# Layer-1 attention: the probabilities' distance to the scores, the route of the maxima's rows, and the loads

**Profile.** How to read it: one execution, slowest core, us unless ns; L and a number is a source line. 1 busy time by engine, 2 the same in 40 slices (tenths; PEclk the granted TensorE clock), 3 DMA queues, 4 the chain that set the end, 5 groups by cost and what they waited for, 6 DMA issues and landing times. The chain is left out here.

```text
span 2325.5 us, 30775 instructions
## 1 busy us (share of the span) xinstructions
PE 1755.6 (75%) x7445; PEld 1023.6 (44%) x7446; DVE 1052.9 (45%) x2661; ACT 718.2 (31%) x1505; POOL 573.4 (25%) x671
## 2 busy tenths in 40 slices
PE   7995597677497276766676677635099999999998
PEld 4664365444254022222222122424066666666665
DVE  4557688333277355545555454434222222222222
ACT  2221253344255044444444345201022222222222
POOL 0002153677510000000000000234322323323232
PEclk9995598555599588878888888766599999999999
DMA  3005100567589323222322321498312212121121
GB/s 122 27 10 204 57 0 1 142 159 157 130 284 324 101 69 89 85 73 86 98 73 75 97 75 55 126 78 93 14 27 30 31 29 32 30 30 30 29 32 26
DMA packets 170866, 187.71 MB, mean 81 GB/s; under 512 B 30145, under 2 KB 145762, under 8 KB 169794
## 3 DMA queue, kind: packets, MB, share of 16 engines
q1 hardware_dynamic: 142370, 149.45, 24.8%
q0 software_dynamic: 27456, 37.31, 9.7%
q10 hardware_dynamic: 992, 0.40, 0.1%
HBM read 117.62 MB, written 67.86 MB: 80 GB/s over the span
## 5 line engine op out<-in xcount | busy, mean ns | idle before, releaser
L1673 DVE TENSOR_REDUCE t_nm<-t_ps 128x1 f32<-128x512 f32 x512 | 326.3, 684 | 299.9 <-PE t_ps L1551 297.0
L1623 ACT ACTIVATE t_pr<-t_ps 128x512 f32<-128x512 f32 x512 | 276.9, 600 | 383.2 <-PE t_ps L1561 382.2
L1561 PE MATMUL t_ps<-t_qs,t_ks 108*128 108x512 bf16 x512 | 224.3, 442 | 205.5 <-DMA t_qs<-t_mT 203.8
L2288 PE MATMUL d_ps<-W,d_xT 128*128 x1136 | 369.4, 468 | 1.2 <-ACT d_xT L2340 1.2
L2379 DVE SCALAR_TENSOR_TENSOR d_a<-d_th,d_ps 128x352 f32<-128x352 f32 x142 | 74.0, 521 | 468.5 <-ACT d_th L2349 364.7
L2288 PEld LDWEIGHTS d_ps<-W,d_xT 128*128 128x128 f32 x1136 | 206.0, 191 | 116.4 <-issue 27.0
L1551 PE MATMUL t_ps<-t_ks,t_qs 96*128 96x512 bf16 x512 | 226.2, 445 | 34.3 <-DMA t_va<-v_heads 27.5
L2327 PE MATMUL d_ps<-W,d_bT 128*128 (+1 forms) x852 | 215.0, 394 | 3.7 <-issue 2.0
L1561 PEld LDWEIGHTS t_ps<-t_qs,t_ks 108*128 108x128 bf16 x512 | 55.2, 109 | 274.1 <-DMA t_qs<-t_mT 150.8
L2242 POOL DMA_INDIRECT d_xg<-rows,d_idx x71 | 69.6, 980 | 421.0 <-DMA d_idx<-slots 388.8
L2327 PEld LDWEIGHTS d_ps<-W,d_bT 128*128 128x128 f32 (+1 forms) x852 | 150.0, 189 | 51.9 <-issue 35.2
(11 more groups left out here) (249 smaller groups left out, 2604.5 us busy)
## 6 DMA issues: line engine op xcount, KB each, us to landing
e_w<-in_w SPq DMA_DIRECT2D x128, 128.0 KB, 2.8
qk<-p_part SPq DMA_DIRECT2D x48, 256.0 KB, 3.5
acc<-b_zero SPq DMA_DIRECT2D x8, 1024.0 KB, 10.6
p_acc<-acc SPq DMA_DIRECT2D x16, 512.0 KB, 6.9
v_heads<-p_v SPq DMA_DIRECT2D x8, 1024.0 KB, 5.7
t_va<-v_heads SPq DMA_DIRECT2D x32, 256.0 KB
t_qs<-qk SPq DMA_DIRECT2D x32, 192.0 KB
t_ks<-qk SPq DMA_DIRECT2D x32, 192.0 KB
```

The lines of the kernel that those rows point to most:

```text
L1561: pe.matmul(ps[:, NBANK + x % NBANK, :], ks[g][0:KS + MR, j, b * P:(b + 1) * P], qs[g][0:KS + MR, j, :], start=True, stop=True).then_inc(z ...
L1623: act.activation(pr[:, x % NPR, :], ps[:, NBANK + x % NBANK, :], ACT.Exp, scale=float(HD) ** -0.5)\
L1673: dve.tensor_reduce(nm[g % 2][:, x:x + 1], ps[:, x % NBANK, :], AX.X, ALU.max, negate=True)\
L2288: last = pe.matmul(ps[:, HB + 2 * half + w, 0:HH], xT[u][:, d, :], m.W[:, bass.ds(off + ((w * DT + d) * H2 + half * HH), HH)], start=(d == ...
```

**Starting point.**

| | before |
|---|---|
| median of 3 runs | 2336.24 us |
| profiled execution, its own time beside its span | span 2325.5 us; the runs took 2335.87 to 2338.15 us |
| PE, DVE, ACT, POOL busy over the span | 75%, 45%, 31%, 25% |
| layer-1 attention, from first matmul to end | 772.7 to about 1464 us |
| first and last of the 512 probability scores (L1561) start | 811.3 and 1459.1 us |
| in 772.5 to 1464: PE, DVE, ACT, POOL busy | 474.82, 360.01, 294.24, 58.11 us of 691.50 |
| mean granted TensorE clock there; DMA share | 0.81; 0.27 |

**Task.**

```python
def _L1_xattn_ref(xq, xk, xv, Wq, bq, Wk, bk, Wv, bv, Wo):
    B, N, _ = xq.shape            # xq is (8, 512, 256)
    M = xk.shape[1]               # 512
    scale = HEAD_DIM ** (-0.5)    # 16 heads of 16
    q = (xq @ Wq.T + bq).reshape(B, N, HEADS, HEAD_DIM).transpose(0, 2, 1, 3)
    k = (xk @ Wk.T + bk).reshape(B, M, HEADS, HEAD_DIM).transpose(0, 2, 1, 3)
    v = (xv @ Wv.T + bv).reshape(B, M, HEADS, HEAD_DIM).transpose(0, 2, 1, 3)
    scores = jnp.einsum('bhnd,bhmd->bhnm', q, k) * scale
    weights = jax.nn.softmax(scores, axis=-1)
    out = jnp.einsum('bhnm,bhmd->bhnd', weights, v)
    out = out.transpose(0, 2, 1, 3).reshape(B, N, EMBED)
    return out @ Wo.T
```

**Modification.** The probabilities move from 6 steps to `2 * CT` = 8 steps behind the scores, the product with v from 7 to 9 steps. The copy out of PSUM to `mT` goes from VectorE to ScalarE, between two exponentials. GpSimd copies the 12 rows of `mT` into the four heads' rows with four copies of 12x512 bf16 in place of the spread DMA, and the probability scores wait for each head's copy by itself. The load of v has a semaphore of its own and is issued apart from the loads of q and k. VectorE writes out group k-3, where it had written out group k-2. The diff, cut to its core:

```diff
-    LAG_T, LAG_O = 6, 7
+    LAG_T, LAG_O = 2 * CT, 2 * CT + 1
...
             def part(k, g, turn, live):      # sync
-                if live[1]:
-                    sp.wait_ge(mT_out, k)
-                    sp.dma_start(qs[(g - 1) % NB][KS:KS + MR, :, :],
-                                 mT[KS:KS + MR, :].unsqueeze(1).to_broadcast([MR, HG, S])).then_inc(mT_spread, 16)
                 if live[0]:
-                    weights(turn - 1, g)
+                    weights(turn(0), g)
+                if live[3] and not (isinstance(k, int) and k + 1 >= GROUPS):
+                    sp.wait_ge(o_done, k - 2)
+                    load_v((g + 1) % NB, turn(1))
                 if live[2] and not (isinstance(k, int) and k + 2 >= GROUPS):
-                    sp.wait_ge(o_done, k - 1)
-                    load((g + 2) % NB, n + 1)
+                    sp.wait_ge(z_done, STEPS * (k - 1))
+                    load_qk((g + 2) % NB, turn(2))
...
+            def spread(k, g):                # gpsimd
+                pool.wait_ge(mT_out, k + 1)
+                apart(m, pool)
+                for j in range(HG):
+                    pool.tensor_copy(qs[g][KS:KS + MR, j, :], mT[KS:KS + MR, :]).then_inc(mT_spread, 1)
+                pool.wait_ge(mT_spread, HG * (k + 1))
+
+            def part(k, g, turn, live):      # gpsimd
+                if live[1]:
+                    cuts(k - 1, (g - 1) % 2)
+                    spread(k - 1, (g - 1) % NB)
+                if live[3]:
+                    gg = (g - 3) % NB
+                    pool.wait_ge(att_done, k - 2)
...
             def maxima_scores(k, turn, g, b, j):          # tensor
-                    pe.wait_ge(k_in[g], 16 * 4 * turn)
+                    pe.wait_ge(k_in[g], 16 * 3 * (turn + 1))
             def probability_scores(k, g, b, j):
-                if b == 0 and j == 0:
+                if b == 0:
...
-                    pe.wait_ge(mT_spread, 16 * (k + 1))
+                    pe.wait_ge(mT_spread, HG * k + j + 1)
-            def times_v(k, g, b):
+            def times_v(k, turn, g, b):
                 if b == 0:
+                    pe.wait_ge(v_in[g], 16 * (turn + 1))
...
-                    if b == 0 and live[1]:
+                    if b == 1 and live[1]:
                         maxima_rows(k - 1, (g - 1) % NB)
-                    if b == CT - 1 and live[2]:
-                        sums_rows(k - 2, (g - 2) % NB)
+                    if b == CT - 1 and live[3]:
+                        sums_rows(k - 3, (g - 3) % NB)
...
+            def maxima_parts_out(k):          # scalar; vector before
+                act.wait_ge(mT_done, k + 1)
+                at_least(act, mT_spread, HG * k)
+                act.activation(mT[KS:KS + MR, :], ps[KS:KS + MR, X, 0:S // 2].bitcast(BF16), ACT.Copy).then_inc(mT_out, 1)
...
                     for j in range(HG):
+                        if live[back]:
+                            probability(k - back, (g - back) % NB, tb, j)
+                        if b == 2 and j == 0 and live[1]:
+                            maxima_parts_out(k - 1)
```

More of the change, by code:

```diff
@@ L1385, in attention_1 @@
     NPR = 8
-    LAG_T, LAG_O = 6, 7
+    LAG_T, LAG_O = 2 * CT, 2 * CT + 1
+    HEAD = 5
     STEPS = CT * HG
@@ L1414, in attention_1 @@
         k_in = [sem(f"t_k_in{g}") for g in range(NB)]
+        v_in = [sem(f"t_v_in{g}") for g in range(NB)]
         s_done = sem("t_s_done")
@@ L1430, in attention_1, with parts @@
         block = ctx.enter_context(nc.Block())
-        def parts(eng, part, last=GROUPS + 2):
+        def parts(eng, part):
             def whole(k):
[L1437 to L1440, removed]
+                part(k, k % NB, lambda d: (k + d) // NB, tuple(d <= k < GROUPS + d for d in range(4)))
+            for k in range(HEAD):
+                whole(k)
+            with eng.Fori(0, GROUPS // NB - 2) as i:
                 for w in range(NB):
-                    part(NB * i + 2 + w, i + (2 + w) // NB + 1, (2 + w) % NB, i, (True, True, True))
-            for k in range(GROUPS - 2, last):
+                    part(NB * i + HEAD + w, (HEAD + w) % NB, lambda d, w=w: i + (HEAD + w + d) // NB, (True, True, True, True))
+            for k in range(GROUPS - 2 * NB + HEAD, GROUPS + 3):
                 whole(k)
@@ L1452, in _, with load_qk @@
         def _(sp):
-            def load(g, n):
+            def load_qk(g, n):
                 def rows(a, c, parts):
@@ L1465, in load, with load_v @@
                     r += parts * HD
+            def load_v(g, n):
                 src = m.v.rearrange("(b t p) (g e) -> p b g t e", p=P, t=CT, g=NGRP)
                 sp.dma_start(va[g][:, :, :], src[:, bass.ds(n, 1), g].rearrange("p a t e -> p (a t) e"))\
-                  .then_inc(k_in[g], 16)
+                  .then_inc(v_in[g], 16)
             for g in range(NB):
-                load(g, 0)
+                load_qk(g, 0)
+                load_v(g, 0)
             def weights(e, piece):
@@ L1485, in weights @@
                 sp.dma_start(dst, src).then_inc(m.w_in, 16)
-            def part(k, turn, g, n, live):
-                if live[1]:
-                    sp.wait_ge(mT_out, k)
-                    sp.dma_start(qs[(g - 1) % NB][KS:KS + MR, :, :],
-                                 mT[KS:KS + MR, :].unsqueeze(1).to_broadcast([MR, HG, S])).then_inc(mT_spread, 16)
+            def part(k, g, turn, live):
                 if live[0]:
-                    weights(turn - 1, g)
+                    weights(turn(0), g)
+                if live[3] and not (isinstance(k, int) and k + 1 >= GROUPS):
+                    sp.wait_ge(o_done, k - 2)
+                    load_v((g + 1) % NB, turn(1))
                 if live[2] and not (isinstance(k, int) and k + 2 >= GROUPS):
-                    sp.wait_ge(o_done, k - 1)
-                    load((g + 2) % NB, n + 1)
+                    sp.wait_ge(z_done, STEPS * (k - 1))
+                    load_qk((g + 2) % NB, turn(2))
             assert GROUPS == NB * E1
-            parts(sp, part, GROUPS + 1)
+            parts(sp, part)
         @block.gpsimd
@@ L1510, in _ @@
                                    base=-c, pattern=[[-PARTS, HG]], channel_multiplier=1).then_inc(preset, 1)
[L1512 to L1517, removed]
-                    apart(m, pool)
[L1519 to L1537, removed]
@@ new lines, in cuts @@
+            def cuts(k, u):
+                pool.wait_ge(max_done, STEPS * (k + 1))
+                at_least(pool, mT_done, k - 1)
+                apart(m, pool)
+                pool.tensor_copy(n3[u][:, :, 0], nm[u][:, :]).then_inc(cut, 1)
+                pool.wait_ge(cut, 5 * k + 1)
+                pool.tensor_tensor(nr[0][:, :], nm[u][:, :], n3[u][:, :, 0], ALU.subtract).then_inc(cut, 1)
+                pool.wait_ge(cut, 5 * k + 2)
+                apart(m, pool)
+                pool.tensor_copy(n3[u][:, :, 1], nr[0][:, :]).then_inc(cut, 1)
+                pool.wait_ge(cut, 5 * k + 3)
+                pool.tensor_tensor(nr[1][:, :], nr[0][:, :], n3[u][:, :, 1], ALU.subtract).then_inc(cut, 1)
+                pool.wait_ge(cut, 5 * k + 4)
+                apart(m, pool)
+                pool.tensor_copy(n3[u][:, :, 2], nr[1][:, :]).then_inc(cut, 1)
@@ new lines, in spread, with part @@
+            def spread(k, g):
+                pool.wait_ge(mT_out, k + 1)
+                apart(m, pool)
+                for j in range(HG):
+                    pool.tensor_copy(qs[g][KS:KS + MR, j, :], mT[KS:KS + MR, :]).then_inc(mT_spread, 1)
+                pool.wait_ge(mT_spread, HG * (k + 1))
+            def part(k, g, turn, live):
+                if live[1]:
[4 more added lines that the diff above has]
+                    pool.wait_ge(att_done, k - 2)
+                    apart(m, pool)
+                    rows = m.att[bass.ds(turn(-3) * S, S), gg * HG * HD:(gg + 1) * HG * HD]
+                    pool.dma_start(rows.rearrange("(t p) w -> p t w", p=P), att[gg % 2][:, :, :])\
+                        .then_inc(att_stored[gg % 2], 16)
@@ L1546, in maxima_scores @@
                 if b == 0 and j == 0:
-                    pe.wait_ge(q_in[g], 16 * 3 * turn)
-                    pe.wait_ge(k_in[g], 16 * 4 * turn)
+                    pe.wait_ge(q_in[g], 16 * 3 * (turn + 1))
+                    pe.wait_ge(k_in[g], 16 * 3 * (turn + 1))
                 x = HG * b + j
@@ L1554, in probability_scores @@
             def probability_scores(k, g, b, j):
-                if b == 0 and j == 0:
-                    if isinstance(k, int) and k < NB:
+                if b == 0:
+                    if j == 0 and isinstance(k, int) and k < NB:
                         pe.wait_ge(picked, k + 1)
-                    pe.wait_ge(mT_spread, 16 * (k + 1))
+                    pe.wait_ge(mT_spread, HG * k + j + 1)
                 x = HG * b + j
@@ L1578, in maxima_rows @@
                 pe.wait_ge(cut, 5 * k + 5)
-                at_least(pe, att_done, k - 1)
+                at_least(pe, att_done, k - 2)
```

(52 more changed lines are left out.)

**Predicted.** It took a DMA round trip, not an engine, to limit layer-1 attention. Without it, 32 groups at 12.7 us from 800 us end near 1206 instead of 1459, giving 2083 us; it predicted 2085, range 2050 to 2145.

**Outcome.** Change in run time: -9.4%.

The changed kernel takes 2117.45 us (median of 4 runs, 2111.49 to 2119.34), the kernel before in the same comparison 2336.05 us: the ratio is 0.9064, 95% interval 0.9044 to 0.9085, so 219 us or 9.4% less. The profiled execution of after has a span of 2109.5 us and belongs to the lowest of its runs, 2111.49 us.

What follows compares the result with a forecast made beforehand.

Steps and rivals of the forecast that it cites:

- The stop vanishes, by the copy and by two more steps: Layer-1 attention: each group's wait for the spread maxima, 203.8 us in all, goes once the DMA leaves the chain.
- Four GpSimd copies take 2 to 2.5 us: Spreading the maxima: four copies of 512, estimated from 1024 elements in 1.04 us, with some 6 us of room.
- The second pass starts near 800 us: First probability scores: they begin at 800 us, as the first wait for the spread, to 811.3 us, goes.
- Without the stop a group takes 12.7 us, three undisturbed steps of 3.17 us and one more: Attention groups: TensorE with its two consumers sets the pace; three steps took 9.51 us, so 12.7 us a group.
- The forecast's sum: Whole kernel: 32 groups at 12.7 us from 800 us end near 1206 instead of 1459, about 253 less, or 2083 us.
- If q and k are released too late, a group takes 14 to 15 us and the kernel 2125 to 2155 us: Loads of q and k: released after the second pass, one group ahead of use, perhaps too short; 2125 to 2155 us.
- At 21 us a group the kernel would be slower, about 2360 us: Group starts: late q and k, with the clock low, cost more than the old wait; about 2360 us; slower 0.03.
- a round trip by DMA: Spread of the maxima: DMA issued at 1111.92 us, its score started at 1121.07, after 7.52 us of idleness.

**Why the prediction was right, and which of its terms was off.**

The prediction was 2085 us in a range of 2050 to 2145; the kernel took 2117.45, against 2336.05 before. It missed its own figure by 32 us, and the range held because it reached as far as a pace of nearly 15 us a group. The main cause of the gain is the one it named. In every group the second-pass scores had stopped for the DMA that spreads the maxima's rows, 203.8 us over 32 groups, with TensorE's clock falling in the stops; after the change they wait 2.6 us, TensorE's mean granted clock in the steady part goes from 0.82 to 0.95, and a group takes 14.2 us in place of 20.3. The kernel before with GpSimd's copies alone took 2115.4 us, which shows that taking that DMA off the chain is enough for the whole of the gain.

- *The stop vanishes, by the copy and by two more steps.* Right, but either half of the change would do. The copies alone gave a ratio of 0.9072; the rest of the change with the DMA kept (the greater distance, the copy to `mT` on ScalarE, the split loads) gave 0.9165, and both together 0.9064. The prediction didn't separate them.
- *Four GpSimd copies take 2 to 2.5 us.* 2.28 us.
- *The second pass starts near 800 us.* It started at 797.7.
- *Without the stop a group takes 12.7 us, three undisturbed steps of 3.17 us and one more.* Right as the pace of TensorE and its consumers: with q and k loaded only once, or with the same bytes in loads of 16 rows, a group took 12.4 and 12.3 us. The 0.3 us over that fits the fourth step having been counted like the mean of the three: in the trace of before these began at 1103.65, 1106.98 and 1110.31 us, the first two held the group's transposes, and the third, with none, ended at 1113.16 after 2.85 us. With 2.85 for the fourth too, a group takes 12.4. But it isn't the pace of the changed kernel. **This is the term that was mis-sized**: 14.2 us, and 1.5 us by 32 groups is 48 us. The forecast's sum had no term for the loads. The last second-pass score was forecast near 1206 us and started at 1251.4, 45 us later. The kernel's time missed the sum's 2083 us by less, 34 us. The profiled execution of after was 8.3 us shorter behind the last of these scores, and the starts are those of single executions where the times are medians: the profiled span of before lay 10.5 us below the median of its runs, that of after 8.0 us.
- *If q and k are released too late, a group takes 14 to 15 us and the kernel 2125 to 2155 us.* The pace was right, the reason only in part. The release stood a group ahead of use as the prediction said, but an earlier one would hardly have helped: the kernel before with GpSimd's copies alone releases its loads a step earlier and also took 14.2 us a group, waiting there for v, which is queued behind q and k. A much earlier release wasn't tried. What took long was the transfer. First issue to first use was 16.9 us in a turn of the trace, and the DMA engines' mean busy share stood at 0.13, which amounts to 2 of 16, for the last third of the group. With the same bytes and the same release, but each load of 48 or 32 rows cut into loads of 16 rows, the kernel took 2054.74 us.
- *At 21 us a group the kernel would be slower, about 2360 us.* It didn't come to that. By the forecast's own sum, from 800 us, 21 us a group gives about 2349; 2360 goes with a start at 811.

The run with loads of 16 rows leads to what lay beneath the old stop too. The loads of 48 and 32 rows, which are three and two parts of 16 rows, seem each to keep to a few engines (the counts are below), and the DMA for the maxima's rows was issued behind them. In the kernel before, with only the loads' shape changed, that DMA landed 2.65 us after its issue and not 9.15, and the kernel took 2093.25 us, 0.898 of before: a larger gain than that of the change under study. The prediction read the 9.15 us as the cost of a round trip by DMA. Most of it, 6.5 us, went with the shape of the loads issued ahead of it, so it was time behind their packets.

How the packets lie was worked out from the starts and durations of the packets in the traces. In the steady part of after, two or three packets are under way in 58% of the time and none in less than 1%. With loads of 16 rows, two or three are under way in 5% of the time and none in 27%. The 4-byte packets of SyncE's queue, read as one end packet for each engine that a DMA runs on, tell the same: about 73 a group with six loads of q and k, about 223 with twelve, and 32 with none. If a load of 3 parts ends on 3 engines, of 2 on 2 and of 1 on 16, six loads give 42 and twelve give 192, with the 32 of the other DMAs 74 and 224. The Trainium skill, on the page "DMA: Bandwidth & Descriptors", section "Why a DMA increments its semaphore by 16 and not by 1", says that a DMA runs on the largest number of engines up to 16 that divides the slowest dimension, size 1 left aside, of both access patterns, and that one issued by SyncE takes the lowest-numbered ones. By that rule the loads of `(3, 16, 2048)` and `(2, 16, 2048)` get 3 and 2 engines and a load of `(16, 2048)` gets 16; the traces agree, with 73 and 223 end packets a group. Which engines they are no row here shows. The twelve loads also do without the broadcast of k; that wasn't tried by itself, but the loads of q, which never had one, are needed to reach these counts.

What stays open: the 12.3 us of a group with loads of 16 rows, where TensorE is busy 98%, weren't taken further. And loads of 16 rows with GpSimd's copies at the old distance weren't tried, so what the distance is worth with such loads isn't known.

**What to carry to other kernels.**

When a small DMA takes long from issue to landing, look at the mean DMA share in steps of about 2 us before replacing it: a plateau at about two sixteenths, as here, can mean that another transfer sits on a few engines and that what is issued behind it waits there. Then try loads whose slowest dimension is 16, and see whether the plateau and the wait go. And a sum for the pace behind a removed wait needs a term for the loads, timed from first issue to landing, since a shorter group also asks for its data sooner.

**What the runs showed of the hardware.**

- A load of q or k of 48 rows of 4 KB, whose source pattern is three parts of 16 rows, is slower than three loads of 16 rows: with six loads, two of them of 48 rows, it was 16.9 us from first issue to first use in a turn, and groups waited for them; with twelve loads of 16 rows no group but the first waited, at 12.3 us a group. The twelve issues took SyncE 5.5 us in a turn of the kernel before with such loads, the six 4.3 us in a turn of the changed kernel.
- GpSimd copied 12x512 bf16 in 612 ns in every one of 128 copies, and VectorE's maxima took 684 ns on average in the kernel with these copies as in the one without.
